# A fused mixer and feed-forward layer: weights moved in 2 KB blocks, and five pieces of work put elsewhere in the order

### What is the reference?

```python
x = x + mixer(layernorm(x)); x = x + ffn(layernorm(x))

def mixer(x):
    a, g = split(x @ W_in)                    # W_in 1024 x 4096
    h = a * sigmoid(g)
    y = silu(causal_depthwise_conv4(h) + b)   # 2048 channels
    return y @ W_out                          # 2048 x 1024

def ffn(x):                                   # W: w_gate, w_up, w_down, 4096 x 1024 each
    def bitlinear(x, w):
        # weights: w / mean|w|, rounded, clipped to -1..1, scaled back
        # x: per token scaled by 127 / max|x|, rounded, clipped, scaled back
        return act_quant(x) @ weight_quant(w).T
    return bitlinear(silu(bitlinear(x, w_gate)) * bitlinear(x, w_up), w_down)
```

### What was edited?

- The weights lie in memory as blocks of 128 rows of 2 KB (512 float32 or 1024 bfloat16 values), four blocks to a chunk of 1 MB, where a chunk was 128 rows of 8 KB. This holds for the inputs, for the stored copies, and for the loads and stores of both.
- On the GpSimd queue the rows of tile 1's LayerNorm are sent out and read back behind more of the ring's stores (behind 10 and 14 of them, where it was 5 and 8).
- The chunks to be summed are loaded two at a time, not one, in the second half of tile 0's projection out, so they run four ahead.
- The matmul of the first scales stands behind all 16 groups of tile 1's projection in (it was behind the 13th), and the scale's VectorE operations stand between the convolution and the product of the 16th group.
- In tile 2's groups the integer conversion and the clamps of tile 0's product stand between the two halves of the mixer's work; tile 3's LayerNorm statistics stand behind the quantizing of w_down; the quantizing of four chunks, not two, stands behind tile 1's eviction.
- The second four halves of tile 0's residual go to `xin`, so that all eight are loaded ahead of the stores.

```diff
--- before.py
+++ after.py
@@ -55,18 +56,18 @@
 
     x_tok = dram("x_tok", [L, D], F32, "ExternalInput")
     x_chn = dram("x_chn", [8, DC, 128, T], F32, "ExternalInput")
-    w_in = dram("w_in", [NA, 128, SW // 2], F32, "ExternalInput")
-    w_out = dram("w_out", [8, 128, SW // 2], F32, "ExternalInput")
-    wg = dram("wg", [NJ, 128, SW], F32, "ExternalInput")
-    wu = dram("wu", [NJ, 128, SW], F32, "ExternalInput")
-    wd = dram("wd", [NJ, 128, SW], F32, "ExternalInput")
+    w_in = dram("w_in", [NA, 4, 128, 512], F32, "ExternalInput")
+    w_out = dram("w_out", [8, 4, 128, 512], F32, "ExternalInput")
+    wg = dram("wg", [2 * NJ, 4, 128, 512], F32, "ExternalInput")
+    wu = dram("wu", [2 * NJ, 4, 128, 512], F32, "ExternalInput")
+    wd = dram("wd", [2 * NJ, 4, 128, 512], F32, "ExternalInput")
     convw_d = dram("convw", [128, 64], F32, "ExternalInput")
     convb_d = dram("convb", [128, 16], F32, "ExternalInput")
     out_tok = dram("out_tok", [L, D], F32, "ExternalOutput")
 
-    r_in = dram("r_in", [NA, 128, SW], BF16, "Internal")
-    r_out = dram("r_out", [8, 128, SW], BF16, "Internal")
-    r_ffn = dram("r_ffn", [3 * NJ, 128, SW], BF16, "Internal")
+    r_in = dram("r_in", [NA, 4, 128, 1024], BF16, "Internal")
+    r_out = dram("r_out", [8, 4, 128, 1024], BF16, "Internal")
+    r_ffn = dram("r_ffn", [3 * NJ, 4, 128, 1024], BF16, "Internal")
     xr_tok = dram("xr_tok", [L, D], F32, "Internal")
     mr_row = dram("mr_row", [8, 2 * T], F32, "Internal")
 
@@ -245,6 +246,10 @@
     def slot(k, off=0):
         return (k % R) * SW + off
 
+    def ring_blocks(k):
+
+        return bass.AP(ring, slot(k), [[R * SW, 128], [1024, 4], [1, 1024]])
+
     def ring_ready(e, k):
         if filled(k):
             e.wait_ge(*filled(k))
@@ -295,6 +300,7 @@
     for g in range(NA):
         for n in range(sum_a1(g), sum_a1(g + 1)):
             stage("abs", n)
+    S_A1 = len(stages)
     for n in range(EARLY):
         stage("quant", n)
     S_GU = len(stages)
@@ -335,6 +341,13 @@
             return (xinI if as_int else xin)[:]
         return (pI if as_int else pbuf)[:, 4096 * s - 34816:4096 * s - 32768]
 
+    def stage_blocks(kind, n):
+
+        s = stages[stage_number[kind, n]][2]
+        buf, w, o = {8: (xd, 2048, 0), 13: (xin, 2048, 0)}.get(
+            s, (pbuf, 16384, 2048 * s if s < 6 else 4096 * s - 34816))
+        return bass.AP(buf, o, [[w, 128], [512, 4], [1, 512]])
+
 
     def x_turned(t, b):
         return d_tr[b].at(5 * t + 1 if t > 1 else t + 1)
@@ -351,8 +364,11 @@
 
     def out_half(t, i):
 
+
         if t + 1 == NT:
             return xb[:, i * 512:i * 512 + 512]
+        if t == 0 and i >= 4:
+            return xin[:, i % 4 * T:(i % 4 + 1) * T]
         return xd[:, i % 4 * T:(i % 4 + 1) * T]
 
     def unit(u):
@@ -408,6 +424,8 @@
                     e.wait_ge(*v_p.at(32 * (t - 1) + 29 + b))
                 elif first:
                     e.wait_ge(*v_glu.at(16 * t + 13 + b))
+                if first and t == 1 and b == 2:
+                    e.wait_ge(*v_wr.at(1))
                 for dh in range(2):
                     e.matmul(pb[2 * b + dh][:], yh[:, tok:tok + 128],
                              ring[:, o + dh * 512:o + dh * 512 + 512],
@@ -490,15 +508,12 @@
         for q in range(8):
             out_proj(0, q)
         for g in range(NA):
-            if g == 14:
-                e.wait_ge(*v_wr.at(1))
             in_proj(1, g)
-            if g == 12:
-
-                e.wait_ge(*v_ws.at(1))
-                e.wait_ge(*v_glu.at(16 + 11))
-                e.matmul(pb[4][:, 0:2], ones[:], wsum[:, 0:2], start=True,
-                         stop=True).then_inc(*p_ws.up())
+
+        e.wait_ge(*v_ws.at(1))
+        e.wait_ge(*v_glu.at(16 + 15))
+        e.matmul(pb[4][:, 0:2], ones[:], wsum[:, 0:2], start=True,
+                 stop=True).then_inc(*p_ws.up())
         for q in range(8):
             out_proj(1, q)
         for u in range(32):
@@ -816,22 +831,23 @@
         for h in range(2):
             ln2_half(0, h)
         for g in range(NA):
-            mixer_post(1, g)
+            mixer_conv(1, g)
+            if g == 15:
+                weight_scales(0)
+            mixer_y(1, g)
             if g == 7:
                 ln1_stats(2)
-            if g == 11:
+            if g == 14:
                 weight_sums(0)
-            if g == 12:
-                weight_scales(0)
         for q in range(8):
-            if q < 7:
+            if q < 6:
                 quantize(2 * q)
                 quantize(2 * q + 1)
             ln1_norm(2, q)
         for b in range(NB):
             out_evict(1, b)
-        quantize(14)
-        quantize(15)
+        for n in range(12, EARLY):
+            quantize(n)
         weight_sums(1)
         ln2_back(0)
         for u in range(32):
@@ -842,21 +858,21 @@
                 quantize(n)
         p_scales(0)
         for g in range(NA):
-            mixer_post(2, g)
+            mixer_conv(2, g)
+            if 4 <= g < 12:
+                p_clamp(0, 2 * g - 8)
+                p_clamp(0, 2 * g - 7)
+            mixer_y(2, g)
             if g == 0:
                 ln2_half(1, 0)
             if g == 2:
                 ln2_half(1, 1)
-            if 4 <= g < 12:
-                p_clamp(0, 2 * g - 8)
-                p_clamp(0, 2 * g - 7)
-            if g == 12:
-                ln1_stats(3)
             if g >= 13:
                 quantize(2 * g + 6)
                 quantize(2 * g + 7)
         for n in range(38, 48):
             quantize(n)
+        ln1_stats(3)
         for i in range(8):
             down_evict(0, i)
         for t in range(1, NT):
@@ -1044,34 +1060,35 @@
             for n in sums[1:]:
                 absolute(n)
         for q in range(8):
-            if q < 7:
+            if q < 6:
                 quantize(2 * q)
                 quantize(2 * q + 1)
             ln1_hi(2, q)
-        quantize(14)
-        quantize(15)
+        for n in range(12, EARLY):
+            quantize(n)
         for u in range(32):
             gate_sig(0, u)
             for n in gu_chunks(u):
                 quantize(n)
         for g in range(NA):
-            mixer_post(2, g)
+            mixer_sig(2, g)
+            if 4 <= g < 12:
+                p_int(0, 2 * g - 8)
+                p_int(0, 2 * g - 7)
+            mixer_y(2, g)
+            if 4 <= g < 12:
+                p_turn(0, 2 * g - 8)
+                p_turn(0, 2 * g - 7)
             if g == 0:
                 ln2_half(1, 0)
             if g == 2:
                 ln2_half(1, 1)
-            if 4 <= g < 12:
-                p_int(0, 2 * g - 8)
-                p_int(0, 2 * g - 7)
-                p_turn(0, 2 * g - 8)
-                p_turn(0, 2 * g - 7)
-            if g == 12:
-                ln1_sqrt(3)
             if g >= 13:
                 quantize(2 * g + 6)
                 quantize(2 * g + 7)
         for n in range(38, 48):
             quantize(n)
+        ln1_sqrt(3)
         for t in range(1, NT):
             if 2 <= t < NT - 1:
                 for g in range(NA):
@@ -1146,8 +1163,8 @@
                 e.wait_ge(*v_xl.at(8 * t - 4 + 2 * i + 2))
             if t == 3 and i < 2:
 
-                e.wait_ge(*v_yl.at(48))
-                e.wait_ge(*a_c2.at(48))
+                for b in range(4):
+                    e.wait_ge(*d_out[b].at(2))
             e.dma_start(out=bass.AP(xin, s * 2 * T, [[4 * T, 128], [T, 2], [1, T]]),
                         in_=bass.AP(x_chn, (t * DC + 2 * i) * 128 * T,
                                     [[T, 128], [128 * T, 2], [1, T]])
@@ -1163,14 +1180,13 @@
             if i < 4:
                 for b in range(NB):
                     e.wait_ge(*d_xrs[b].at(t + 1))
-            n = 2 * t + i // 4
-            if n:
-                e.wait_ge(*d_out[s].at(n))
+            if t:
+                e.wait_ge(*d_out[s].at(2 * t + i // 4))
             else:
 
                 e.wait_ge(*v_yl.at(48))
                 e.wait_ge(*a_c2.at(48))
-            e.dma_start(out=xd[:, s * T:(s + 1) * T],
+            e.dma_start(out=out_half(t, i),
                         in_=block(xr_tok, t, i // 2, i % 2)).then_inc(*d_xd[s].up())
 
         def out_store(t, i):
@@ -1183,20 +1199,21 @@
             stage, t, i, _ = uses[k]
             e.wait_ge(*filled(k))
             if stage == "in":
-                dst = bass.AP(r_in, i * 128 * SW, [[SW, 128], [1, SW]])
+                dst = bass.AP(r_in, i * 128 * SW, [[1024, 128], [128 * 1024, 4], [1, 1024]])
             elif stage == "out":
-                dst = bass.AP(r_out, i * 128 * SW, [[SW, 128], [1, SW]])
+                dst = bass.AP(r_out, i * 128 * SW, [[1024, 128], [128 * 1024, 4], [1, 1024]])
             else:
                 m = ("gate", "up", "down").index(stage)
-                dst = bass.AP(r_ffn, (m * NJ + i) * 128 * SW, [[SW, 128], [1, SW]])
-            e.dma_start(out=dst, in_=ring[:, slot(k):slot(k, SW)]
```

(50 more changed lines are left out.)

### Where does the old version spend its time?

How to read it: one execution, slowest core, us unless ns; L and a number is a source line. 1 busy time by engine, 2 the same in 40 slices (tenths; PEclk the granted TensorE clock), 3 DMA queues, 4 the chain that set the end, 5 groups by cost and what they waited for, 6 DMA issues and landing times.

```text
span 3589.9 us, 41894 instructions; the slowest of 8 cores (3564.9 to 3589.9 us)
## 1 busy us (share of the span) xinstructions
PE 3352.9 (93%) x15073; PEld 1514.9 (42%) x15380; DVE 1757.8 (49%) x2523; ACT 936.1 (26%) x1346; POOL 174.3 (5%) x310
## 2 busy tenths in 40 slices
PE   7889968899579999999999999999999999999997
PEld 3334423344234444444444444444444444444443
DVE  6564534555525435554355535554355534462362
ACT  3452543423421212222122302212122211222112
POOL 0000000000010010000000000000000001000000
PEclk9999989899899999999999999999999999999998
DMA  9798988854485764347553664437653565236545
GB/s 296 236 312 261 253 270 295 277 184 147 129 274 166 199 214 132 131 165 204 182 147 141 194 187 145 149 141 211 200 147 118 176 199 186 96 153 164 164 164 141
DMA packets 272380, 677.59 MB, mean 189 GB/s; under 512 B 181680, under 2 KB 181680, under 8 KB 207664
## 3 DMA queue, kind: packets, MB, share of 16 engines
q1 hardware_dynamic: 72416, 487.66, 41.6%
q0 software_dynamic: 35024, 146.32, 11.7%
q10 hardware_dynamic: 164736, 40.91, 6.9%
HBM read 551.07 MB, written 81.82 MB: 176 GB/s over the span
## 4 chain that ended last, share of the span: by engine, by line
PE 77%; DMA 9%; DVE 5%; ACT 3%; issue 3%; SPq 1%; ACTq 1%; POOL 0%; DVEq 0%; another core or an unknown queue 0%; POOLq 0%
PE pb L450 12%; PE pb L452 11%; PE pb L472 11%; PE pb L389 9%; PE pb L391 9%; PE pb L390 9%; PE pb L412 5%; PE pb L416 5%; PE pb L420 5%; DMA pbuf<-wd 2%; DMA r_in<-ring 2%; DMA pbuf<-wg 1%; DMA r_ffn<-xd 1%; DMA xd<-xr_tok 1%; ACT pbuf L921 1%
## 5 line engine op out<-in xcount | busy, mean ns | idle before, releaser
L450 PE MATMUL pb<-ring,xq 128*128 128x512 bf16 x2048 | 787.2, 384 | 54.7 <-DVE ring L790 17.9
L389 PE MATMUL pb<-xnh,ring 128*128 128x512 bf16 x2008 | 765.4, 381 | 35.3 <-DVE ring L605 14.7
L391 PE MATMUL pb<-xnh,ring 128*128 128x512 bf16 x2007 | 764.3, 381 | 2.4 <-issue 0.2
L390 PE MATMUL pb<-xnl,ring 128*128 128x512 bf16 x2006 | 764.1, 381 | 2.1
L452 PE MATMUL pb<-ring,xq 128*128 128x512 bf16 x1967 | 755.4, 384 | 0.0
L472 PE MATMUL pb<-ring,pbuf 128*128 128x512 bf16 x2007 | 452.2, 385 | 60.0 <-DVE ring L790 40.1
L1005 ACT ACTIVATE pbuf<-pb,rg 128x512 f32<-128x512 f32 x256 | 174.8, 687 | 686.5 <-PE pb L452 624.2
L709 DVE SCALAR_TENSOR_TENSOR pbuf<-pb,rg,pbuf 128x512 f32<-128x512 f32 x256 | 191.5, 748 | 317.8 <-ACT pbuf L1005 317.8
L472 PEld LDWEIGHTS pb<-ring,pbuf 128*128 128x128 bf16 x2048 | 202.4, 99 | 308.7 <-issue 74.5
L450 PEld LDWEIGHTS pb<-ring,xq 128*128 128x128 bf16 x2048 | 202.7, 99 | 302.3 <-issue 67.5
L412 PE MATMUL pb<-ring,yh 128*128 128x512 bf16 x1004 | 302.3, 381 | 21.1 <-DVE pbuf L621 14.3
(11 more groups left out here) (124 smaller groups left out, 2182.4 us busy)
## 6 DMA issues: line engine op xcount, KB each, us to landing
ring<-r_ffn SPq DMA_DIRECT2D x172, 1024.0 KB, 5.8
ring<-r_in SPq DMA_DIRECT2D x112, 1024.0 KB, 6.1
ring<-r_out SPq DMA_DIRECT2D x56, 1024.0 KB, 6.8
pbuf<-wg SPq DMA_DIRECT2D x32, 1024.0 KB, 17.1
pbuf<-wd SPq DMA_DIRECT2D x32, 1024.0 KB, 11.8
xb<-x_tok POOLq DMA_DIRECT2D x60, 512.0 KB, 9.0
pbuf<-wu SPq DMA_DIRECT2D x26, 1024.0 KB, 13.5
r_ffn<-ring POOLq DMA_DIRECT2D x20, 1024.0 KB, 10.8
```

Of the source, the lines that this page charges most:

```text
L389: e.matmul(bank[:], lh, rh, start=(c == 0), stop=False)
L390: e.matmul(bank[:], lh, rl, start=False, stop=False)
L391: i = e.matmul(bank[:], ll, rh, start=False, stop=(c == DC - 1))
L450: e.matmul(gb[:], lhs, ring[:, og:og + 512], start=(c == 0), stop=(c == DC - 1))
```

### How fast was the old version?

| | before |
|---|---|
| time, three runs | 3603.1, 3653.8, 3973.0 us |
| the profiled execution's own time | 3591.6 us |
| its span, slowest core | 3589.9 us (cores 3564.9 to 3589.9) |
| granted clock, mean over the cores | 0.972 to 0.977 |
| TensorE matmuls busy | 3352.9 us, 93% |
| VectorE busy | 1757.8 us, 49% |
| ScalarE busy | 936.1 us, 26% |
| DMA | 677.6 MB, 189 GB/s mean |

### What happened to the run time?

Run time went down by 1.4%.

The changed kernel takes 3,567.9 us at the median of four runs (3,561.6 to 3,623.2), and its ratio to the kernel before is 0.9861, with a 95% interval of 0.9824 to 0.9898: about 50 us of 3,608, and by the interval 37 to 63. The plain averages lie 44 us apart: 3,610 us over 18 runs of the kernel before, taken here and beside the experiments, and 3,566 over three of the changed one. Predicted were 55 us less and 3,550 us.

The account below looks back on a forecast made before the run. TensorE was taken as the limit overall, with only the first 1,100 us open to the change. Terms of 20, 8, 8, 12 and 7 us made 55 off 3,603 us: 3,550 us predicted, range 3,495 to 3,635.

Parts of the forecast that it names:

- the blocks at no cost: Weight loads in 2 KB blocks: four packets for one, with no cost or gain by packet size counted.
- The way to the other side: Loaded stretch: a fixed cost per packet adds some 100 us, ending at 3,690 us; slower by over 2%: 0.10.
- The clock and the scale, 28 us: Tile 1's projection: 20 of the 31 us wait for the sums, plus 8 for the 0.81 clock in that stretch.
- The store queue, 8 us: Ring stores no longer behind LayerNorm's rows on their queue: 8 us, from the projection's 13 us wait for a split block.
- Tile 2's order, 12 us: Tile 2's groups: clamps in gaps and statistics behind quantizing start down's chunks earlier; 12 us of a 40.1 us wait.
- The residual, 7 us: Residual halves loaded ahead take most of 10.4 us from a 15.1 us wait; 7 us credited.

### Why was the prediction right, and which of its steps was wrong?

**The main cause.** The gain is that of the moved work, and the blocks take part of it back. With the moves alone, in rows of 8 KB, the ratio was 0.9874 (0.9818 to 0.9931) and in a second run 0.9813 (0.9773 to 0.9854); with the blocks alone it was 1.0052 (1.0030 to 1.0073); the whole change is at 0.9861. In averages of the time: the moves alone took 58 us off 3,610, the blocks alone added 15, and both together took off 44. On the median of the eight cores the moves bring tile 3's projection forward by 64 to 65 us, from 1,301.6 to 1,237 us, and the blocks put 44 to 45 us of that back, to 1,281.5. By themselves they cost 42 us there.

**What failed: the blocks at no cost.** The prediction held 7.3 KB and 3.5 KB packets of two queues beside each other, found 21.4 and 21.7 GB/s, and counted nothing. These were two queues and two kinds of work; size was not the only thing that differed. On the same queue, a 2.0 KB packet took 104 ns where one of 7.3 KB took 340, so the rate fell from 21.4 to 19.2 GB/s per engine. From 24 to 720 us the engines, at a busy share of 0.94, moved 282 GB/s at the median of the cores (279 to 287) where the moves alone had 290 to 292. There the issue of a chunk also took 2.3 us at the median in place of 0.33, presumably since more packets stood in the queue than it took at once; that reason for the longer issue is inferred, the times are measured. By the Trainium skill, DMA: Bandwidth & Descriptors, Specifications, runs of 512 B and more move at line rate, which would make 2 KB free; the trace disagrees by a tenth. The same page of the Trainium skill, in the section Anatomy of one DMA, which is on GpSimd's queue, has it that many descriptors can be emitted before the extra cost shows; on SyncE's queue this holds in the trace where the engines have slack (0.36 us an issue against 0.32) and not where they are full. The way to the other side that the prediction named, a fixed cost per packet, was thus real. It was priced at 24 ns a packet, from the transposes, and 100 us, and its end of 3,690 us is neither 3,603 nor 3,548 plus 100. The two sizes on one queue give 15 ns a packet; the blocks cost the median core 42 to 45 us up to tile 3, and the time 15. It should have stood in the sum, not only among the rivals.

**The clock and the scale, 28 us, were mis-ascribed.** The prediction credited 20 us for moving the scale's matmul behind tile 1's projection, and 8 for the clock. The wait of 30.9 us for the sums did vanish (1 to 3 us on the eight cores). But with the scale put back and the loads kept four ahead the wait was 8 us at the median of the cores, and with the scale moved and the loads not ahead it was 21 to 23. Either cure does most of the work. In blocks of 2 KB tile 1's projections in and out took 317 us with neither, 294 with the scale's move alone, 289 with the loads ahead alone, and 284 to 295 in four kernels with both. The prediction gave the loads ahead no term. The clock in 450 to 540 us rose from 0.81 to 0.98, but 13 of the 17 us read off it lay inside the wait itself, in 30 us in which TensorE ran for 0.7 us at a clock of 0.50 to 0.66. That part was counted twice, and some 4 us were there to be had, not 8.

**The store queue, 8 us, was about right.** With the rows of LayerNorm put back ahead of the stores, a wait of 12 to 15 us for a split block came back on every core, and tile 0's projection in took 187 us in place of 174 to 183.

**Tile 2's order, 12 us, was right in size and in its reason, in blocks.** The prediction had the chunks of w_down start earlier. With the old order of clamps and statistics put back, TensorE waited 29.4 us for the first of these chunks at the median of the cores, and with the new order 17.8: 12 us. The projection before it took 175.5 and 171.4 us. The later chunks of down did not come sooner (85 us with either order); that they come in rounds of four loads, as the prediction had it, was not tried. In rows of 8 KB the first wait fell alike, but down grew from 77 to 84 us with the moves, so that 7 to 8 us stayed.

**The residual, 7 us, was right.** Tile 1's gate and up took 139 us with four halves ahead and 128 to 132 with eight.

**A gain that the sum left out.** Tile 0's gate and up waited 9.4 us for the eviction of tile 1's projection. With the blocks alone this wait was still there, and in every kernel with the moves it is gone. The change has VectorE do this eviction ahead of two more chunks' quantizing, which is the likely cause; it was not put back by itself.

**What evened the sum.** The moves give 65 us on a median core where 55 were predicted, and the blocks take 45 back, so the median core gains only 20 us up to tile 3, and 23 in its whole span on average (3,579 to 3,556). The other 20 or so of the 44 us by which the average time fell were not predicted: the cores lie closer together. On average the time was 31 us above the median core before and 10 us after. Rows of 8 KB had single waits of 16 to 24 us in a stretch of late landings on 6 of 24 traced cores, blocks of 2 KB on none of 64. The time is that of the slowest core, so this counts in full. The total of 55 us was near by luck: a missed cost and a missed gain cancel in large part.

**What stays open.** Why no load is that late with 2 KB blocks. Runs of the same instructions differ by up to 12 us at the median core in the loaded stretch, so moves worth less than that are told from their own stage and wait, not from the total.

### What carries over to other kernels?

In a stretch where the DMA engines are full, price the number of packets: compare sizes on the same queue, and look at how long the issue of one transfer takes. Where the time is that of the slowest of several cores, read the spread as well as the median: a change can cost each core and still help the one that counts. A wait that ends on data from a loaded queue can be cured by loading sooner or by asking later, and here the two gains did not add. Before a low clock is priced beside a wait, look whether it was low in the wait: then it is the same time counted twice.

### What was not expected of the hardware?

- A packet of 2.0 KB took 104 ns and one of 7.3 KB 340, on the same queue in the steady part: by a line through both, an estimate, about 15 ns belong to the packet, whatever its size.
- With the engines at 0.94, issuing a load of 1 MB in 2 KB blocks took 2.3 us at the median and 23 us at most over the eight cores, and 0.33 us at the median and 3.3 at most in rows of 8 KB.
- Ring loads with a median landing of 6 us landed up to 44.6 us after their issue in rows of 8 KB, and at most 28.6 us in blocks of 2 KB over 64 cores. Where that happened the transposes on another queue were late too, by up to 55 us, and the core moved as little as 50 GB/s at a full busy share.
